# Graph attention over an image on one core: host-laid transposed and neighbour copies of x, three slots per step

## The chip, the cores and the metric

One Trainium2 chip, one of its cores. The metric is device time in microseconds of one execution, from first to last instruction with what lies around them. Engines are called PE (TensorE), DVE (VectorE), ACT (ScalarE), POOL (GpSimd) and SP (SyncE, which here issues the DMAs).

## The reference

For each of 16 images x has 256 channels and 64 x 32 pixels (n = 2048), in float32:

```
alpha = relu(bn(wa @ x)); sigma = relu(bn(ws @ x))          # 32 channels each
att   = softmax(where(spatial 8-neighbours, alpha^T sigma, NEG))   # n x n
h_s   = x @ att^T
Gc    = x @ x^T                                              # 256 x 256
catt  = softmax(where(|c - d| == 1, Gc, NEG))                # two entries per row
h_p   = catt @ x
out   = (1 - gama) * x + gama * elu(h_s + h_p)
```

So each pixel attends to its eight neighbours, and each channel takes a softmax-weighted sum of the channel below and the one above.

## The kernel before, in words

**Tiles.** Channel 2p + h lies on partition p, half h. An image is cut into four quarters of 512 pixels; one quarter is one step, 64 steps (`STEPS`) in all. A window (`WIN`) is four image rows, 128 pixels; an image has 16 of them plus half a window at the end (17 in all, `GROUPS + 1`), and a step has four (`GQ`). Three images of x are held (`xs`), two of each of `near` (the neighbour channel of each channel) and `upper` (x with pixels, the "keys", on partitions, made by transposes on PE).

**Work of an image.** `transpose_x` (L487) transposes two windows (four 128 x 128 transposes) into a PSUM bank and ACT's `move_xt` (L256) copies them to `upper`; this happens twice per step, 8 times per image. `project_query`, `project_odd`, `project_even` (L504, L514, L529) make alpha and sigma for the whole image in bank `gb`; ACT moves them with batch norm and relu. `project_odd` also transposes the last half window (L525). `gram_band` (L540) multiplies keys with keys in blocks of 32 channels, 17 groups by 4 blocks, in four parts spread over the slot q = 0 of its own image. DVE picks three bands from it (`gram_pick`), PE shifts one by a partition (`shift_gram`), and DVE and ACT make the two softmax weights (`gram_softmax_in`, `exp_gram`, `gram_softmax_out`), in slot q = 1.

**Work of a step s.** PE `scores` (L558, two steps at once, for even s); DVE `maxima` adds the mask and takes the row maximum; ACT `exp_scores` with row sums; DVE `normalise`; PE `transpose_probs` into bank `tr`; DVE `move_probs` (L387) to SBUF; ACT `weigh_own` (L295) writes catt times the own partition's neighbour, plus 1, into the two `z` banks of the step; DVE `mix_channels` (L393) adds the other neighbour from `near`; PE `z_sums` (L584, two phases of 9 products, each a pair of matmul records) adds the attention sums; ACT `exp_z`, DVE `elu_out` finish the ELU; POOL `keep_x` and `add_elu` blend with x, and SP stores. `transpose_probs` and `transpose_x` share the one bank `tr`; after the first image all projections and Gram sums share the one bank `gb`. The last three steps (from `TAIL`) are blended by DVE's `add_tail`.

**Order.** All order is written out by hand: each engine has a list of calls per slot t, and semaphores tie them. In slot t run the scores of step t, `mix_channels` of t-1, `z_sums` of t-2 and the ELU of t-3, so a step takes four slots. The projections of image b + 1 run in slots q = 1 (query), 2 (odd) and 3 (even) of image b. A projection waits until ACT has moved the one before it out of `gb`.

**DMA.** SP loads x by quarters (512 KB), and builds `near` by four SBUF-to-SBUF copies per quarter from x shifted by a partition (`build_near`, L175), after a memset on POOL. Each slot issues one x quarter two images ahead, four near copies one image ahead, and one store.

```
L508                 if b > 0:
L509                     pe.wait_ge(catt_done, b)
L517                 if b > 0:
L518                     pe.wait_ge(query_out, b + 1)
L531                 if b > 0:
L532                     pe.wait_ge(odd_out, 2 * (b + 1))
```

Of the kernel before, what the change touches and what calls it, by code (L numbers as in the profile page):

```python
# [7 lines left out]
HID = C // 8  # L8
P = 128
# [18 lines left out]
EDGE = ODD  # L28
SPREAD = 112
NEARS = 4 * 16  # L30
# [7 lines left out]
TAIL = STEPS - 3  # L38
# [3 lines left out]
def graph_attention(nc, x, w_t, vectors, constants, out):  # L42
# [12 lines left out]
    with ctx:  # L55
# [10 lines left out]
        near = [sb(f"near{j}", [P, HALF, N]) for j in range(2)]  # L66
        upper = [sb(f"upper{j}", [P, GROUPS + 1, C]) for j in range(2)]
# [31 lines left out]
        def xt_bank(b, q, i):  # L99
            return tr if b else (tr, score[0], score[1], gb)[(2 * q + i) % 4]  # L100
# [8 lines left out]
        x_in = [[sem(f"x_in{j}{q}") for q in range(QUARTERS)] for j in range(XBUFS)]  # L109
        near_in = [[sem(f"near_in{j}{q}") for q in range(QUARTERS)] for j in range(2)]  # L110
        stored = [sem(f"stored{i}") for i in range(BLENDS)]
        pads_done = sem("pads_done")
        near_zero = sem("near_zero")
# [41 lines left out]
        slots = range(-QUARTERS, STEPS + 3)  # L155
# [8 lines left out]
        def _(sp):  # L164
            def load_x(b, q):
                if b >= XBUFS:
                    s = (b - XBUFS) * QUARTERS + q
# [3 lines left out]
                    sp.wait_ge(near_in[(b - XBUFS) % 2][q], NEARS * ((b - XBUFS) // 2 + 1))  # L171
                sp.dma_start(xs[b % XBUFS][:, :, cols(q)], x_img[b][:, :, q * QN:(q + 1) * QN])\
                    .then_inc(x_in[b % XBUFS][q], 16)

            def build_near(b, q):  # L175
                sp.wait_ge(x_in[b % XBUFS][q], 16 * (b // XBUFS + 1))
                if b < 2:
                    sp.wait_ge(near_zero, b + 1)
                if b >= 2:
                    sp.wait_ge(mix_done, 2 * ((b - 2) * QUARTERS + q) + 2)  # L180
                j, signal = b % 2, near_in[b % 2][q]
                xb = xs[b % XBUFS]
                for lo, hi in ((0, SPREAD), (SPREAD, P - 1)):
                    sp.dma_start(near[j][lo + 1:hi + 1, 0, q * QN:(q + 1) * QN], xb[lo:hi, 1, cols(q)]).then_inc(signal, 16)
                    sp.dma_start(near[j][lo:hi, 1, q * QN:(q + 1) * QN], xb[lo + 1:hi + 1, 0, cols(q)]).then_inc(signal, 16)
# [14 lines left out]
            load_x(0, 0)  # L200
            for q in range(1, QUARTERS):
                load_x(0, q)
            sp.dma_start(const[:, C_BAND:], constants[:, C_BAND:]).then_inc(masks_in, 16)
            for t in slots:
                b, q = t // QUARTERS, t % QUARTERS
                if t == -3:
                    sp.wait_ge(even_done, 1)
                elif b + 1 < B:
                    first = 2 * QUARTERS + (-1 if t == -4 else t + 3 if t < 0 else 2 * t + 3)
                    sp.wait_ge(xt_done, min(first, 2 * STEPS))  # L210
                if b + 2 < B:
                    load_x(b + 2, q)
                if b + 1 < B:
                    build_near(b + 1, q)
                if real(t - 3):
                    store(t - 3)
# [4 lines left out]
        def _(pool):  # L221
            def keep_x(s):
# [3 lines left out]
                pool.wait_ge(x_in[b % XBUFS][q], 16 * (b // XBUFS + 1))  # L226
# [19 lines left out]
            for j in range(2):  # L246
                nc.gpsimd.memset(near[j][:, :, :], 0.0).then_inc(near_zero, 1)
            for t in slots:
                if real(t - 1):
                    keep_x(t - 1)  # L250
                if 0 <= t - 3 < TAIL:
                    add_elu(t - 3)

        @block.scalar
        def _(act):
            def move_xt(b, q, i):  # L256
                g = GQ * q + 2 * i
                act.wait_ge(xt_done, 2 * QUARTERS * b + 2 * q + i + 1)
                if b >= 2:
                    act.wait_ge(z_done, (b - 2) * QUARTERS + q + 1)  # L260
                nc.scalar.activation(upper[b % 2][:, g:g + 2, :],  # L261
                                     xt_bank(b, q, i)[:, :].rearrange("p (v c) -> p v c", v=2), ACT.Copy).then_inc(xt_out, 1)
# [6 lines left out]
            def move_odd(b):  # L269
                act.wait_ge(odd_done, b + 1)  # L270
                pj = projections(b)[1]
                nc.scalar.activation(key[b % 2][:, EVEN:EVEN + ODD], pj[:, 0:ODD], ACT.Relu, bias=bn[:, 7, 1:2],
                                     scale=bn[:, 6, 1:2]).then_inc(odd_out, 1)
                if b >= 2:
                    act.wait_ge(z_done, (b - 1) * QUARTERS)
                nc.scalar.activation(upper[b % 2][0:KEYS, GROUPS, :], pj[0:KEYS, EDGE:EDGE + C], ACT.Copy)\
                    .then_inc(odd_out, 1)
# [16 lines left out]

            def weigh_own(s, h):  # L295
# [9 lines left out]
            def exp_z(s, h):  # L305
                act.wait_ge(z_done, s + 1)
                if s >= TAIL + 2:
                    act.wait_ge(tail_done, 2 * (s - 2 - TAIL) + 2)
                elif s >= 2:
                    act.wait_ge(blend_done, s - 1)  # L310
# [8 lines left out]
            for q in range(QUARTERS):  # L319
                for i in range(2):  # L320
                    move_xt(0, q, i)
# [4 lines left out]
            for t in range(STEPS + 3):  # L326
                b, q = t // QUARTERS, t % QUARTERS
                for h in range(HALF):
                    if real(t - 3):
                        exp_z(t - 3, h)  # L330
                if q == 1 and 0 <= b < B:
                    exp_gram(b)
                if b + 1 < B:
                    move_xt(b + 1, q, 0)
                if q == 2 and 0 < b + 1 < B:
                    move_query(b + 1)
                if q == 3 and 0 < b + 1 < B:
                    move_odd(b + 1)
                if q == 1 and real(t):
                    exp_scores(t)  # L340
                for h in range(HALF):
                    if real(t - 1):
                        weigh_own(t - 1, h)
                if q != 1 and real(t):
                    exp_scores(t)
                if b + 1 < B:
                    move_xt(b + 1, q, 1)
                if q == 3 and b + 1 < B:
                    move_even(b + 1)

        @block.vector
        def _(dve):
# [34 lines left out]
            def move_probs(s):  # L387
                dve.wait_ge(pt_done, s + 1)
                if s >= 2:
                    dve.wait_ge(z_done, s - 1)  # L390
                nc.vector.tensor_copy(probs_t[s % 2][:, :], tr[:, :]).then_inc(pt_out, 1)  # L391

            def mix_channels(s, h):  # L393
                b, q = s // QUARTERS, s % QUARTERS
                dve.wait_ge(near_in[b % 2][q], NEARS * (b // 2 + 1))
                dve.wait_ge(product_done, 2 * s + h + 1)
                zh = z[s % 2][h]
                nc.vector.scalar_tensor_tensor(zh[:, :], near[b % 2][:, h, q * QN:(q + 1) * QN], catt[:, h, h:h + 1],  # L398
                                               zh[:, :], ALU.mult, ALU.add).then_inc(mix_done, 1)

            def elu_out(s, h):
                dve.wait_ge(ez_done, 2 * s + h + 1)
                nc.vector.scalar_tensor_tensor(elu[s % 2][:, h, :], elu[s % 2][:, h, :], 1.0, z[s % 2][h][:, :],  # L403
                                               ALU.min, ALU.max).then_inc(elu_done, 1)

            def add_tail(s, h):
                dve.wait_ge(elu_done, 2 * s + h + 1)
                dve.wait_ge(keep_done, s + 1)
                nc.vector.scalar_tensor_tensor(blend[s % BLENDS][:, h, :], elu[s % 2][:, h, :], vec[:, V_GAMA:V_GAMA + 1],
# [46 lines left out]
            for t in slots:  # L456
                b, q = t // QUARTERS, t % QUARTERS
                if q == 1 and 0 <= b < B:
                    gram_softmax_in(b)
                for h in range(HALF):  # L460
                    if real(t - 3):
                        elu_out(t - 3, h)
                for h in range(HALF):
                    if TAIL <= t - 3 < STEPS:
                        add_tail(t - 3, h)
                if real(t):
                    maxima(t)
                if q == 1 and 0 <= b < B:
                    gram_softmax_out(b)
                if real(t - 1):  # L470
                    move_probs(t - 1)
                if q == 1 and 0 <= b < B:
                    normalise(t)
                for h in range(HALF):
                    if real(t - 1):
                        mix_channels(t - 1, h)
                if q == 0 and 0 <= b < B:
                    gram_pick(b)
                if q != 1 and real(t):
# [3 lines left out]
        def _(pe):  # L483
# [3 lines left out]
            def transpose_x(b, q, i):  # L487
                xb = xs[b % XBUFS]
                pe.wait_ge(x_in[b % XBUFS][q], 16 * (b // XBUFS + 1))
                k, to = 2 * QUARTERS * b + 2 * q + i, xt_bank(b, q, i)  # L490
                if b > 0:
                    pe.wait_ge(xt_out, k)
                    if i == 1 and k > 2 * QUARTERS + 1:
                        pe.wait_ge(pt_out, k // 2 - QUARTERS)
                elif k >= 4:
                    pe.wait_ge(xt_out, k - 3)
                for v in range(2):
                    at0 = (GQ * q + 2 * i + v) * WIN
# [212 lines left out]
```

## Time and profile before

| | us |
|---|---|
| median of the two runs | 463.58 (457.96 and 469.20) |
| the profiled execution | 462.44 |
| its span, first to last instruction | 460.6 |
| busy: PE, DVE, ACT, POOL | 426.9, 351.0, 339.7, 296.2 |
| mean granted PE clock | 0.966 |
| HBM read, written | 34.00 MB, 33.55 MB |

A busy time is the union of an engine's instructions; overlapping ones count once. PE's weight loads have an own row (PEld) and lie under its matmuls. In the chain of waits each line is a piece of the work that ended last, and a piece's length there is the time from its start to the start of the next; in a timeline it is the time to the end of its last instruction, which may lie behind the next one's start. A DMA share is the mean over 16 engines.

### The profile page before, as it was taken

The page shows a single profiled execution, that of the slowest core. Times are in us where ns is not written, and L with a number is a line of the kernel's source. Part 1 is how long each engine was busy: PE and PEld are TensorE (multiplying, and loading weights), DVE is VectorE, ACT ScalarE, POOL GpSimd, SP SyncE. Part 2 cuts the span into 40 slices and gives each one's busy share as a digit, 9 for nine tenths or more (in the row PEclk, how much of TensorE's full clock was granted, in tenths as well). Part 3 has the DMA queues.
Part 4 walks back from the last instruction along what each step waited for, and adds up shares of the span by engine and source line. Part 5 has one row for each costly group of instructions (what it writes and reads, how often), then busy time and mean ns, then how long its engine had stood idle before and what let it go on. Part 6 is the DMA issues. An engine that isn't in the chain of part 4 may idle for free.

```text
span 460.6 us, 18206 instructions
## 1 busy us (share of the span) xinstructions
PE 426.9 (93%) x7120; PEld 322.4 (70%) x7120; DVE 351.0 (76%) x1138; ACT 339.7 (74%) x980; POOL 296.2 (64%) x198
## 2 busy tenths in 40 slices
PE   7849999998999999999999989998999999999774
PEld 3426867677686777777676767767777786767764
DVE  1145878877888897888788877886778887897895
ACT  5446778685877978787887868685786868788561
POOL 5301676577587667867686767867568577776770
PEclk9969999999999999999999999999899999999976
DMA  7694688687787978877887868777587787846223
GB/s 221 184 259 134 203 248 251 197 259 212 238 250 233 273 215 269 246 225 221 252 268 226 258 207 255 240 231 240 161 261 233 236 236 248 270 147 215 109 108 123
DMA packets 55750, 102.05 MB, mean 222 GB/s; under 512 B 6256, under 2 KB 6640, under 8 KB 55664
## 3 DMA queue, kind: packets, MB, share of 16 engines
q1 hardware_dynamic: 55376, 100.81, 71.1%
q8 instruction: 57, 0.93, 0.9%
q14 instruction: 29, 0.24, 0.2%
q10 hardware_dynamic: 288, 0.07, 0.1%
HBM read 34.00 MB, written 33.55 MB: 147 GB/s over the span
## 4 chain that ended last, share of the span: by engine, by line
PE 74%; DVE 16%; issue 3%; DMA 3%; ACT 2%; SPq 1%; DVEq 0%; ACTq 0%
PE z L485 26%; PE gb L485 20%; PE tr L500 13%; PE score L485 7%; PE tr L581 6%; DVE elu L403 4%; DMA x<-x_dram 3%; DVE score L374 2%; DVE probs L383 2%; DVE probs_t L391 2%; PE gb L525 1%; DVE neg_max L374 1%; DVE gb L418 1%; DVE band L414 1%; ACT score L288 1%
## 5 line engine op out<-in xcount | busy, mean ns | idle before, releaser
L485 PE MATMUL z<-probs_t,upper 64*128 64x128 f32 (+1 forms) x2304 | 177.0, 288 | 2.2 <-issue 2.0
L485 PEld LDWEIGHTS z<-probs_t,upper 64*128 64x128 f32 x2304 | 158.7, 194 | 22.2 <-issue 20.8
L239 POOL TENSOR_TENSOR blend<-elu,blend 128x1024 f32<-128x1024 f32 x61 | 144.3, 2366 | 9.4 <-POOL elu L235 0.5
L229 POOL TENSOR_SCALAR blend<-x,mix 128x1024 f32<-128x1024 f32 x64 | 72.1, 1127 | 101.8 <-DMA out_dram<-blend 101.7
L403 DVE SCALAR_TENSOR_TENSOR elu<-elu,z 128x512 f32<-128x512 f32 x128 | 82.0, 682 | 37.2 <-ACT elu L311 37.1
L288 ACT ACTIVATE score<-score,neg_max 128x128 f32<-128x128 f32 x256 | 86.8, 339 | 26.9 <-DVE neg_max L374 26.9
L261 ACT ACTIVATE upper<-tr 128x512 f32<-128x512 f32 x122 | 73.2, 600 | 39.5 <-PE tr L500 38.7
L311 ACT ACTIVATE elu<-z 128x512 f32<-128x512 f32 x128 | 69.8, 604 | 41.8 <-PE z L485 41.8
L235 POOL TENSOR_SCALAR elu<-elu,vec,mix 128x1024 f32<-128x1024 f32 x61 | 72.9, 1196 | 35.1 <-DVE elu L403 35.1
L398 DVE SCALAR_TENSOR_TENSOR z<-near,catt,z 128x512 f32<-128x512 f32 x128 | 89.7, 745 | 0.0
L500 PE MATMUL tr<-const,x 128*128 128x128 f32 x488 | 78.9, 285 | 10.4 <-DVE probs_t L391 6.0
L374 DVE CUSTOM_DVE_ANT_0 score<-score,const 128x128 f32<-128x128 f32 x256 | 66.5, 321 | 26.5 <-PE score L485 26.5
L302 ACT ACTIVATE z<-x,catt 128x512 f32<-128x512 f32 x128 | 83.8, 697 | 2.2 <-DVE elu L403 2.2
L500 PEld LDWEIGHTS tr<-const,x 128*128 128x128 f32 x488 | 54.1, 145 | 38.3 <-issue 33.4
L485 PE MATMUL gb<-x,wt 128*32 128x512 f32 (+2 forms) x720 | 65.9, 484 | 3.4 <-DMA x<-x_dram 3.4
L288 ACT ACTIVATION_READ_ACCUMULATOR score<-score,neg_max 128x1 f32 x256 | 53.0, 207 | 0.0
L581 PE MATMUL tr<-const,probs 128*128 128x128 f32 x256 | 42.4, 289 | 3.8 <-DVE probs L383 2.7
L383 DVE TENSOR_TENSOR probs<-score,row_inv 128x512 f32<-128x512 f32 x64 | 44.2, 691 | 2.2
L391 DVE COPY probs_t<-tr 128x512 f32<-128x512 f32 x64 | 43.8, 685 | 1.3 <-PE tr L581 1.2
L485 PE MATMUL score<-key,query 32*64 32x128 f32 x1024 | 35.3, 274 | 3.1 <-DVE probs L383 2.4
L485 PEld LDWEIGHTS gb<-x,wt 128*32 128x32 f32 x720 | 19.0, 110 | 26.2 <-issue 12.0
L485 PE MATMUL gb<-upper 128*32 128x33 f32 (+1 forms) x2176 | 33.6, 198 | 3.5 <-issue 2.9
(64 smaller groups left out, 257.6 us busy)
## 6 DMA issues: line engine op xcount, KB each, us to landing
x<-x_dram SPq DMA_DIRECT2D x64, 512.0 KB, 6.0
out_dram<-blend SPq DMA_DIRECT2D x61, 512.0 KB, 4.6
near<-x SPq DMA_DIRECT2D x128, 224.0 KB, 4.4
near<-x SPq DMA_DIRECT2D x128, 30.0 KB, 4.1
out_dram<-blend SPq DMA_DIRECT2D x6, 256.0 KB, 2.0
const<-constants_dram SPq DMA_DIRECT2D x1, 243.5 KB, 8.0
const<-constants_dram SPq DMA_DIRECT2D x1, 128.0 KB, 2.2
wt<-w_dram ACTq DMA_DIRECT2D x1, 64.0 KB, 2.7
```

Of the source, the lines that this page charges most:

```text
L229: nc.gpsimd.tensor_scalar(blend[s % BLENDS][:, :, :], xs[b % XBUFS][:, :, cols(q)], mix[:, 0:1], 0.0 if s < TAIL else mix[:, 1:2], ALU.mul ...
L235: nc.gpsimd.tensor_scalar(elu[s % 2][:, :, :], elu[s % 2][:, :, :], vec[:, V_GAMA:V_GAMA + 1], mix[:, 1:2], ALU.mult, ALU.add).then_inc(ga ...
L239: nc.gpsimd.tensor_tensor(blend[s % BLENDS][:, :, :], elu[s % 2][:, :, :], blend[s % BLENDS][:, :, :], ALU.add).then_inc(blend_done, 1)
L261: nc.scalar.activation(upper[b % 2][:, g:g + 2, :], xt_bank(b, q, i)[:, :].rearrange("p (v c) -> p v c", v=2), ACT.Copy).then_inc(xt_out, 1)
L288: last = nc.scalar.activation(at, at, ACT.Exp, bias=neg_max[s % 2][:, v:v + 1], scale=-1.0, accum_out=row_sum[s % 2][:, v:v + 1])
L302: nc.scalar.activation(z[s % 2][h][:, :], xs[b % XBUFS][:, 1 - h, cols(q)], ACT.Identity, scale=catt[:, h, 1 - h:2 - h], bias=1.0).then_in ...
L374: last = nc.vector.tensor_tensor_reduce(at, at, mask, -1.0, TOP, ALU.add, ALU.min, neg_max[s % 2][:, v:v + 1])
L398: nc.vector.scalar_tensor_tensor(zh[:, :], near[b % 2][:, h, q * QN:(q + 1) * QN], catt[:, h, h:h + 1], zh[:, :], ALU.mult, ALU.add).then_ ...
L403: nc.vector.scalar_tensor_tensor(elu[s % 2][:, h, :], elu[s % 2][:, h, :], 1.0, z[s % 2][h][:, :], ALU.min, ALU.max).then_inc(elu_done, 1)
L485: return nc.tensor.matmul(o, l, r, start=start, stop=stop, skip_group_check=True, **kw)
L500: last = nc.tensor.transpose(to[:, v * C + h * P:v * C + (h + 1) * P], xb[:, h, at0:at0 + WIN], ident)
L581: last = nc.tensor.transpose(tr[:, v * P:(v + 1) * P], probs[s % 2][:, v, :], ident)
```

## The change

The host hands over two more arrays: `x_t`, the keys of windows 2 and 3 of each quarter and of the last half window, with pixels on partitions (9 x 256 floats per partition and image), and `x_near`, for each channel its neighbour on the other partition, by quarters.

- `near` is loaded from `x_near`, one DMA of 512 KB per quarter; the four SBUF copies, POOL's memset and `near_zero` go.
- x is loaded by halves of an image (1 MB), keys by two pieces (512 and 640 KB) per image. `upper` becomes `turned` (windows 0 and 1 of a quarter, still transposed by PE) and `loaded`; `by_key` picks between them. `transpose_x` and `move_xt` run once per step, five steps ahead; the edge transposes and their move go.
- In slot t run scores and `mix_channels` of step t, `transpose_probs`, `move_probs` and `z_sums` of t-1, the ELU of t-2. `move_probs` is now ACT's. `TAIL` starts one step later.
- Projections run in the order odd, query, even (slots q = 0, 1, 2), query in front of that slot's `z_sums`. The Gram band of image b + 1 runs in one piece in slot q = 3 of image b, its softmax in q = 0.
- SP waits in each slot for the scores, the transposed probabilities and the first z phase before it issues.

Core of the diff:

```
+        def by_key(b, g):
+            at = g // GQ * 2 + g % 2
+            return turned[b % 2][:, at, :] if g % GQ < 2 and g < GROUPS else loaded[b % 2][:, at, :]
...
+            def load_near(b, q):
                 if b >= 2:
                     sp.wait_ge(mix_done, 2 * ((b - 2) * QUARTERS + q) + 2)
+                sp.dma_start(near[b % 2][:, q, :, :], x_near[b, q]).then_inc(near_in[b % 2][q], 16)
+            def load_by_key(b, i):
+                if b >= 2:
+                    sp.wait_ge(z_done, (b - 2) * QUARTERS + 2 * i + 2)
+                part = slice(4 * i, 4 * i + 4 + i)
+                sp.dma_start(loaded[b % 2][:, part, :], x_t[b][:, part, :]).then_inc(loaded_in[b % 2][i], 16)
...
+            load_x(0, 0)
+            load_x(0, 1)
+            load_by_key(0, 0)
+            load_by_key(0, 1)
+            sp.dma_start(const[:, C_BAND:], constants[:, C_BAND:]).then_inc(masks_in, 16)
+            sp.wait_ge(xt_done, QUARTERS)
+            load_x(1, 0)
+            sp.wait_ge(even_done, 1)
+            load_near(0, 0)
+            load_x(1, 1)
...
+            for t in range(STEPS + 2):
+                if real(t):
+                    sp.wait_ge(score_done, t - t % 2 + 2)
+                    if t > 0:
+                        sp.wait_ge(pt_done, t)
                 if b + 1 < B:
+                    load_near(b + 1, q)
+                if t > 0 and real(t):
+                    sp.wait_ge(z_half, t)
+                if q % 2 == 0 and b + 2 < B:
+                    load_x(b + 2, q // 2)
+                if q == 1 and b + 1 < B:
+                    load_by_key(b + 1, 1)
+                if q == 3 and b + 2 < B:
+                    load_by_key(b + 2, 0)
+                if real(t - 2):
+                    store(t - 2)
...
 ACT, slot t
+                if q == 3 and ahead:
+                    move_even(b + 1)
+                exp_z(t - 2, h)
+                if q == 0 and b < B:
+                    exp_gram(b)
+                move_probs(t - 1)
+                if q == 1 and ahead:
+                    move_odd(b + 1)
+                weigh_own(t, h)
+                exp_scores(t)
+                move_xt((t + 5) // QUARTERS, (t + 5) % QUARTERS)
+                if q == 1 and ahead:
+                    move_query(b + 1)
...
 DVE, slot t
+                if q == 0 and b < B:
+                    gram_softmax_in(b)
+                elu_out(t - 2, h)
+                if q == 0 and b < B:
+                    gram_softmax_out(b)
+                maxima(t)
+                if q == 3 and ahead:
+                    gram_pick(b + 1)
+                mix_channels(t, h)
+                normalise(t)
...
 PE
             def project_query(b):
+                    pe.wait_ge(odd_out, b + 1)
             def project_odd(b):
+                for i in range(2):
+                    pe.wait_ge(x_in[b % XBUFS][i], 16 * (b // XBUFS + 1))
+                    pe.wait_ge(catt_done, b)
             def project_even(b):
+                    pe.wait_ge(query_out, b + 1)
+            def gram_band(b):
+                pe.wait_ge(xt_out, QUARTERS * (b + 1))
+                if b > 0:
+                    pe.wait_ge(even_out, b + 1)
+                for i in range(2):
+                    pe.wait_ge(loaded_in[b % 2][i], 16 * (b // 2 + 1))
...
 PE, slot t
+                transpose_probs(t - 1)
+                if q % 2 == 0 and real(t):
+                    scores(t)
+                if q == 1 and ahead:
+                    project_query(b + 1)
+                if q == 3 and ahead:
+                    gram_band(b + 1)
+                z_sums(t - 1, 0)
+                transpose_x((t + 5) // QUARTERS, (t + 5) % QUARTERS)
+                z_sums(t - 1, 1)
+                if q == 0 and ahead:
+                    project_odd(b + 1)
+                if q == 2 and ahead:
+                    project_even(b + 1)
+                if q == 3 and ahead:
+                    shift_gram(b + 1)
```

The guards `if real(...)` around single calls are left out in the last three lists.

## Rows read from the trace of the kernel before

**Rows 1.** Window: from:to, length, busy us (count) PE PEld DVE ACT POOL, PEclk, DMA share, GB/s.
```profile
60.40:406.00 345.60, 335.27 (x5757) 255.40 (x5758) 279.12 (x904) 270.92 (x785) 241.83 (x156) 0.99 0.78 238
```

**Rows 2.** Chain of waits through one image: start us, us, what.
```profile
141.09 1.85 PE gb L485 x16
142.95 0.59 PE tr L500 x4
143.53 1.03 PE score L485 x32
...
145.15 1.25 PE z L485 x18
146.41 1.00 PE gb L485 x16
...
151.87 1.22 PE gb L485 x16
...
155.61 0.39 PE gb L485 x32
...
160.24 0.63 PE gb L485 x40
...
167.06 0.98 PE gb L485 x5
```

**Rows 3.** Timeline of ACT in the next image: start us, us, line, tiles.
```profile
170.69 1.30 ACT L302 ACTIVATE z<-x,catt 128x512 f32<-128x512 f32 x2
171.92 0.33 ACT L288 ACTIVATE score<-score,neg_max 128x128 f32<-128x128 f32 x1
...
173.20 0.22 ACT L288 ACTIVATION_READ_ACCUMULATOR score<-score,neg_max 128x1 f32 x1
...
175.44 1.09 ACT L311 ACTIVATE elu<-z 128x512 f32<-128x512 f32 x2 [0.66 <-PE z L485]
176.41 0.60 ACT L261 ACTIVATE upper<-tr 128x512 f32<-128x512 f32 x1
176.89 0.58 ACT L272 ACTIVATE key<-gb,bn 128x256 f32<-128x256 f32 x1
```

**Rows 4.** Timeline of DVE in that image.
```profile
167.04 0.69 DVE L383 TENSOR_TENSOR probs<-score,row_inv 128x512 f32<-128x512 f32 x1
167.65 1.40 DVE L398 SCALAR_TENSOR_TENSOR z<-near,catt,z 128x512 f32<-128x512 f32 x2
...
188.39 0.17 DVE L423 TENSOR_TENSOR gb<-gb,const 128x3 f32<-128x3 f32 x1
...
188.94 1.27 DVE L403 SCALAR_TENSOR_TENSOR elu<-elu,z 128x512 f32<-128x512 f32 x2
190.13 0.29 DVE L374 CUSTOM_DVE_ANT_0 score<-score,const 128x128 f32<-128x128 f32 x1
...
191.08 0.15 DVE L433 TENSOR_REDUCE pair_sum<-gb 128x2 f32<-128x4 f32 x1
...
191.56 0.69 DVE L391 COPY probs_t<-tr 128x512 f32<-128x512 f32 x1
```

**Rows 5.** Window at the start, HBM loads only.
```profile
5.00:10.00 5.00, 3.55 (x21) 2.04 (x19) 0.32 (x2) 2.49 (x6) 4.55 (x2) 1.00 1.00 350
```

**Rows 6.** Chain of waits: x of image 0, and z of the first and last steps.
```profile
3.22 8.00 DMA x<-x_dram
...
41.54 1.25 PE z L485 x18
...
453.45 1.34 PE z L485 x18
```

**Rows 7.** Timeline of PE around its longest stall in mid-kernel.
```profile
319.88 0.25 PE L485 MATMUL gb<-upper 64*32 64x33 f32 x3 [1.49 <-issue]
320.06 2.36 PE L485 MATMUL z<-probs_t,upper 64*128 64x64 f32 x18
```

**Rows 8.** Window after that stall, with the granted clock.
```profile
320.00:322.00 2.00, 2.00 (x20) 1.96 (x19) 1.46 (x5) 0.00 (x0) 1.53 (x1) 0.53 0.15 55
```

More of the change, by code:

```diff
@@ L65, in graph_attention @@
         xs = [sb(f"x{j}", [P, HALF, N + 4 * W]) for j in range(XBUFS)]
-        near = [sb(f"near{j}", [P, HALF, N]) for j in range(2)]
-        upper = [sb(f"upper{j}", [P, GROUPS + 1, C]) for j in range(2)]
+        near = [sb(f"near{j}", [P, QUARTERS, HALF, QN]) for j in range(2)]
+        turned = [sb(f"turned{j}", [P, GROUPS // 2, C]) for j in range(2)]
+        loaded = [sb(f"loaded{j}", [P, LOADED, C]) for j in range(2)]
         const = sb("const", [P, C_ALL])
@@ L270, in move_odd @@
                 act.wait_ge(odd_done, b + 1)
[L271 to L277, printed above, removed]
+                nc.scalar.activation(key[b % 2][:, EVEN:EVEN + ODD], projections(b)[1][:, 0:ODD], ACT.Relu,
+                                     bias=bn[:, 7, 1:2], scale=bn[:, 6, 1:2]).then_inc(odd_out, 1)
             def move_even(b):
@@ L293, in exp_gram, with move_probs @@
                 nc.scalar.activation(powers, gram_d[:, :, :], ACT.Exp).then_inc(gram_exp, 1)
+            def move_probs(s):
+                act.wait_ge(pt_done, s + 1)
+                if s >= 2:
+                    act.wait_ge(z_done, s - 1)
+                nc.scalar.activation(probs_t[s % 2][:, :], tr[:, :], ACT.Copy).then_inc(pt_out, 1)
             def weigh_own(s, h):
@@ L319, in _ @@
             for q in range(QUARTERS):
-                for i in range(2):
-                    move_xt(0, q, i)
+                move_xt(0, q)
             act.wait_ge(bn_done, 1)
@@ L325, in _ @@
             move_even(0)
-            for t in range(STEPS + 3):
+            move_xt(1, 0)
+            for t in range(STEPS + 2):
                 b, q = t // QUARTERS, t % QUARTERS
+                ahead = b + 1 < B
+                if q == 3 and ahead:
+                    move_even(b + 1)
                 for h in range(HALF):
-                    if real(t - 3):
-                        exp_z(t - 3, h)
-                if q == 1 and 0 <= b < B:
+                    if real(t - 2):
+                        exp_z(t - 2, h)
+                if q == 0 and b < B:
                     exp_gram(b)
-                if b + 1 < B:
-                    move_xt(b + 1, q, 0)
-                if q == 2 and 0 < b + 1 < B:
-                    move_query(b + 1)
[L337 to L349, printed above, removed]
+                if real(t - 1):
+                    move_probs(t - 1)
+                if q == 1 and ahead:
+                    move_odd(b + 1)
+                for h in range(HALF):
+                    if real(t):
+                        weigh_own(t, h)
+                if real(t):
+                    exp_scores(t)
+                if t + QUARTERS + 1 < STEPS:
+                    move_xt((t + 5) // QUARTERS, (t + 5) % QUARTERS)
+                if q == 1 and ahead:
+                    move_query(b + 1)
         @block.vector
@@ L455, in _ @@
             dve.wait_ge(masks_in, 16)
-            for t in slots:
+            gram_pick(0)
+            for t in range(STEPS + 2):
                 b, q = t // QUARTERS, t % QUARTERS
-                if q == 1 and 0 <= b < B:
+                ahead = b + 1 < B
+                if q == 0 and b < B:
                     gram_softmax_in(b)
                 for h in range(HALF):
[L461 to L465, printed above, removed]
+                    if real(t - 2):
+                        elu_out(t - 2, h)
+                    if TAIL <= t - 2 < STEPS:
+                        add_tail(t - 2, h)
+                if q == 0 and b < B:
+                    gram_softmax_out(b)
                 if real(t):
                     maxima(t)
[L468 to L473, printed above, removed]
-                for h in range(HALF):
[L475 to L479, printed above, removed]
+                if q == 3 and ahead:
+                    gram_pick(b + 1)
+                for h in range(HALF):
+                    if real(t):
+                        mix_channels(t, h)
+                if real(t):
                     normalise(t)
@@ L521, in project_odd @@
                         odd = xb[:, h, q * QN + 2 * W:(q + 1) * QN + 2 * W].rearrange("p (v m) -> p v m", m=WIN)[:, :, 0:KEYS]
-                        mm(pj[q * HID:(q + 1) * HID, 0:ODD], wt[:, h, HID:], odd,
-                           h == 0, h == HALF - 1, tile_position=(0, q * HID))
-                for h in range(HALF):
-                    last = nc.tensor.transpose(pj[0:KEYS, EDGE + h * P:EDGE + (h + 1) * P],
-                                               xb[:, h, GROUPS * WIN:GROUPS * WIN + KEYS], ident)
+                        last = mm(pj[q * HID:(q + 1) * HID, 0:ODD], wt[:, h, HID:], odd,
+                                  h == 0, h == HALF - 1, tile_position=(0, q * HID))
                 last.then_inc(odd_done, 1)
@@ new lines, in _ @@
+            gram_band(0)
+            pe.wait_ge(even_out, 1)
+            for i in range(2):
+                for h in range(HALF):
+                    last = mm(z[i][h][:, :], zeros_b[:, 0:P], zeros_b[:, :], True, True)
+            last.then_inc(z_open, 1)
+            transpose_x(1, 0)
+            shift_gram(0)
+            for t in range(STEPS + 1):
+                b, q = t // QUARTERS, t % QUARTERS
+                ahead = b + 1 < B
+                if real(t - 1):
+                    transpose_probs(t - 1)
+                if q % 2 == 0 and real(t):
+                    scores(t)
+                if q == 1 and ahead:
+                    project_query(b + 1)
+                if q == 3 and ahead:
+                    gram_band(b + 1)
+                if real(t - 1):
+                    z_sums(t - 1, 0)
+                if t + QUARTERS + 1 < STEPS:
+                    transpose_x((t + 5) // QUARTERS, (t + 5) % QUARTERS)
+                if real(t - 1):
+                    z_sums(t - 1, 1)
+                if q == 0 and ahead:
@@ L658, in _ @@
-                if q == 0 and 0 <= b < B:
-                    shift_gram(b)
+                if q == 3 and ahead:
+                    shift_gram(b + 1)
 def shape_constants():
```

190 lines of the change are left out of this document (60 added, 130 removed).

## The prediction

> **What bounds the kernel now.** I read the busy times by window first, then the chain of waits, then the timelines of the single engines. Between 60 and 406 us [rows 1] TensorE (PE) is busy 335.3 of 345.6 us, 97%; VectorE (DVE) 279.1, ScalarE (ACT) 270.9, GpSimd (POOL) 241.8; the DMA engines are 78% busy at 238 GB/s, and the granted clock is 0.99. The chain of waits agrees: within one image [rows 2] it runs from one PE group straight to the next. The image starts with `project_query` at 141.09 and the next one at 167.06: 25.97 us for four steps. The starts in the same rows give each group's price on PE, start to next start: four transposes 0.59, a pair of steps' scores 1.03, a z phase (18 matmul records) 1.25, query 1.85, odd 1.00, even 1.22, Gram parts three times 0.39 and once 0.63. Before: 8 x 1.25 z, 8 x 0.59 for x, 4 x 0.59 for the probabilities, 2 x 1.03 scores, 4.07 projections, 1.80 Gram, and some 0.5 for the edge transposes and the shift: 25.5 of the 25.97. PE is the bound; only less PE work, or a better chain behind it, can shorten a step.
>
> **PE work removed.** `transpose_x` is issued once per step and no longer twice: 4 x 0.59 = 2.36 us per image. The two edge transposes go, about 0.25. The Gram band keeps its 136 matmul records, 1.8 in one run. New PE work per image: 10.0 + 2.36 + 2.36 + 2.06 + 4.07 + 1.75 + 0.25 (shift, estimate) = 22.9 us, 3.1 less than an image takes now. Were that all, a step would take 5.7 us for 6.5.
>
> **What is late next.** In place of four slots per step (scores at t, mix at t+1, sums at t+2, ELU at t+3) the sums now follow the scores by one slot and the ELU by two. So I follow one image through the new orders. ACT rows [rows 3], start to next start: `exp_z` pair 0.97 (done after 1.09), a PSUM move of 512 columns 0.48 (done 0.60), `move_odd` 0.45 (0.58), `weigh_own` pair 1.23 (1.30), `exp_scores` 1.4 (1.5). DVE [rows 4]: normalise 0.2 + 0.69, mix pair 1.40, softmax_in 0.55 (0.63), ELU pair 1.19, maxima 0.95, softmax_out 0.48. `move_probs` goes from DVE to ACT, where it replaces one of the two x moves: ACT's image stays near 20 us, DVE's falls by 4 x 0.61 to some 19; POOL's step (1.12 + 1.2 + 2.4, about 4.7) is unchanged. None of the three is the bound by work. By order they are. With zero at the end of z in slot q=3, and 0.03 to 0.1 us for a hand-over:
> - q=0: step t-1's normalise ends at 0.56, so the transposes start at 0.66 though PE was free at 0.18 (0.48 idle). DVE runs softmax_in to 1.03, both ELUs to 2.22, softmax_out; the weights are ready at 2.78, and ACT, which has waited since about 1.9, runs weigh to 4.04 and exp to 5.5, DVE the normalise to 6.46. PE: scores, z, x transposes, z to 5.37, odd to 6.37.
> - q=1: transposes from 6.56 (0.19 idle), done 7.22; ACT moves them and then odd, done 8.31. `project_query` waits for `odd_out` and stands ahead of z in PE's queue: it starts at 8.41, 1.26 us idle, with both z phases, the next ELU and so the next exp queued behind it. z ends at 13.4.
> - q=2: z waits 0.15 for `move_probs`; z ends 18.3, even 19.5.
> - q=3: ACT has `move_even` ahead of `exp_z`, so both wait for the end of even; Gram waits for it, 0.24 idle. DVE then does ELU, maxima, gram_pick, mix and normalise, the last done 0.56 after z, at 25.2 + 0.56, where the walk began.
> PE's idle time is 0.48 + 0.19 + 1.26 + 0.15 + 0.24 = 2.3, and 22.9 + 2.3 = 25.2 us per image, 6.3 per slot. Most of the 3.1 us is given back as waits for ACT. Bounds: 22.9 if the order costs nothing; 26.8 if PE waits another 0.4 in every slot, as a PSUM read or a hand-over that the old order hid.
> The kernel now is also slower than its steady image: its steps from first to last z take (454.8 - 42.8)/63 = 6.54 [rows 6], 0.05 above 6.49, although the last image has less work per step; single stalls such as the one in [rows 7] make it up. I keep 0.1 per slot for such stalls: 6.4.
>
> **DMA.** Per image x is 2.10 MB, out 2.10, near 2.10 and keys 9 x 128 x 256 x 4 = 1.18: 7.47 MB where there were 6.3, with 12 issues for 24. Now 238 GB/s at 0.78 busy [rows 1] is 305 GB/s at full share; HBM loads alone reach 350 [rows 5], which I take, since no copy inside SBUF is left. So 7.47 MB cost 21 to 22 us (24.5 by 305), under 25.2. A near piece is issued four slots ahead of its use, an x half two to three, so a late one is hidden as long as the engines keep up. SP's new waits (`score_done`, `pt_done`, `z_half`) hold behind them the stores of step t-2, of which four are buffered; I cost them at nothing. If the queues are full, that cover is gone at once.
> The Trainium skill (DMA: Bandwidth & Descriptors, "Where 436 GB/s comes from") speaks against this part: HBM transfers are bound at about 358 GB/s by the HBM side, transfers inside SBUF at 435, and the change moves all neighbours from the second kind to the first. By it 7.47 MB would be an estimated 20.9 us, still hidden. The trace doesn't show the gap this way round: the mixture with SBUF copies is the slower one.
>
> **Start and end.** The start is mostly loading: the last x piece is issued at 3.2 and lands 11.2 [rows 6]. Halves land together a little earlier, 10.4; two quarters of transposes then take 1.2, projections 4.1, Gram 1.8 in one run (it needs 1.2 MB of keys, which lie behind x: in by 13), four opening matmuls 1.1, transposes, shift: 19.5. Slot 0 takes 5.6 (scores, softmax, maxima, exp, normalise), slot 1 6.5, and I add 2 for a slow clock after the idle time there: the first step's z ends at 33.5 and not at 42.8 [rows 6], where the old order needed x of image 1 early, behind near copies. 59 slots x 6.4 = 377.6; the last four steps, without work ahead, 22 at 5.5; from the last z to the end 5.8 as now. 33.5 + 377.6 + 22 + 5.8 = 438.9 span. The profiled execution has 1.9 us around its span (462.44 for 460.6), so 440.8; it stands 1.1 us under the median of the two runs, 463.58. I say 440.
>
> **Rivals.**
> - Clock. After a stall of 1.49 us in gb [rows 7] the clock falls to its half, 1.2 GHz (0.53 in the window at 320, [rows 8]); a z phase takes 2.36 for 1.25, and two phases and small groups make it 2.9 us longer. The gap at q=1 is 1.26 us with transposes and 0.19 of waiting in front, nearly that. Each drop costs 2.9 where PE sets the chain. For: it is just under the one case that fell. Against: many shorter stalls here fell nowhere (mean 0.99, [rows 1]). Once per image: 440 + 16 x 2.9 = 486; it decides for slower from 12 drops on. With five to eleven drops it is 455 to 472, no change.
> - PE stays the bound, that is the ACT chain has more play than my walk: 5.8 a slot, 33.5 + 342 + 22 + 7.7 = 405. For: the busy sums. Against: `odd_out` ahead of query is a hard order, two hand-overs long.
> - The DMA engines are full. If HBM reads and stores together reach only 281 GB/s, an image takes 26.6 us, 6.65 a slot: 33.5 + 392 + 28 = 454 and, with x late at its start, to 465. For: stretches of share 1 exist now. Against: rows 5.
>
> **Chances.** My forecast (428 to 454) 0.55; PE bound (below 428) 0.12; few clock drops 0.10 and full DMA 0.09, both within 2%; a clock drop in nearly each image, slower, 0.14. So faster by over 2% 0.67, same 0.19, slower 0.14; 2% is about what a measurement of this kernel tells from no change. The range, 422 to 468, leaves out most of the PE-bound case and the full clock case.
>
> **What would show it.** Right: PE's busy share falls to about 90% mid-kernel; query waits about 1.3 us for ACT's odd move in each image; ACT waits for the softmax weights at q=0; image period near 25.5; DMA share 0.85 to 0.9; z of step 0 ends near 33. Wrong: waits for DMA of x or near; clock below 0.95 in the middle; a period under 24 or over 26.5.

## The result and the profile after

The changed kernel takes 487.91 us (479.04 to 501.06, 11 runs) against 461.13 for the kernel before (10 runs): a ratio of 1.048, 95% interval 1.042 to 1.054. It is slower, where 440 was forecast. The ratio compares only the fast runs of both kernels, which is why it is below the ratio of the medians, 1.058. The profiled execution took 492.92 us, its span is 491.1.

The page after: busy times, granted clock and DMA share in 40 slices, queues, HBM traffic and two DMA issues.

```profile
PE 420.3 (86%) x6832; PEld 322.4 (66%) x6832; DVE 313.6 (64%) x1072; ACT 341.2 (69%) x964; POOL 291.7 (59%) x198
...
PEclk8989799999679997976989769997999999689785
DMA  8798788988569896866888768897877889456223
...
q1 hardware_dynamic: 40256, 119.93, 74.0%
q8 instruction: 54, 0.88, 0.8%
...
HBM read 86.43 MB, written 33.55 MB: 244 GB/s over the span
...
x<-x_dram SPq DMA_DIRECT2D x32, 1024.0 KB, 7.5
near<-x_near_dram SPq DMA_DIRECT2D x64, 512.0 KB, 5.3
```

PE's busy time fell by only 7 us against the table of before, although some 3 us of work per image are gone: the clock row has 6s and 7s all along it. The mean clock is 0.883 for 0.966, so 2 x 0.117 x 491 = 115 us were spent at 1.2 GHz, where it was 31. Everything planned of the DMAs came: HBM reads of 86 MB, x in pieces of 1 MB. Nearly the same window as [rows 1], and then PE's waits over the whole execution (us in total, times, longest us):

```profile
60.40:400.00 339.60, 299.89 (x5076) 232.20 (x5070) 227.24 (x779) 248.48 (x710) 219.29 (x142) 0.91 0.80 261
```

```profile
PE gb L493 <- ACT key L289: 17.1, 15, 1.1
PE z L493 <- issue: 16.8, 6, 4.0
...
PE gb L493 <- issue: 11.7, 19, 4.3
...
PE tr L589 <- DVE probs L399: 7.3, 11, 1.1
```

The wait for ACT's odd move is the predicted one, 1.14 us per image. But the two rows released by "issue", which is a wait for nothing that the profile shows, sum to 28.5 us with up to 4.3 us at once; before, such waits on PE summed to 5.8 us, the longest that of [rows 7]:

```profile
PE gb L485 <- issue: 2.9, 3, 1.5
```

PE is busy 88% of the window, near the forecast 90%, but its clock there is 0.91, under the 0.95 that the prediction named as a sign of being wrong. The chain of waits through two neighbouring images:

```profile
143.24 0.57 ACT key L289
...
143.85 1.92 PE gb L493 x16
...
168.91 1.92 PE gb L493 x16
...
178.77 1.21 PE gb L493 x16
...
180.77 1.48 PE gb L493 x126
...
184.10 0.97 PE z L493 x13
185.07 2.38 issue
187.45 0.49 PE z L493 x4
...
190.66 2.32 PE z L493 x18
```

From query to query the first image takes 25.06 us ([rows 2]: 25.97), within 0.2 of the walk. The next has the Gram run at 180.77, a stall of 2.38 us at 185.07 in the z phase behind it, and then z phases of 2.32 for 1.25; its next query is at 198.73, an image of 29.8 us. Another such place on PE's timeline, and the windows behind it:

```profile
121.22 0.32 PE L493 MATMUL gb<-turned 128*32 128x33 f32 x14 [0.20 <-issue]
...
122.17 0.52 PE L493 MATMUL gb<-loaded 128*32 128x33 f32 x23
...
123.18 0.27 PE L493 MATMUL z<-probs_t,loaded 64*128 64x128 f32 x1
127.47 1.01 PE L493 MATMUL z<-probs_t,loaded 64*128 64x128 f32 x6 [4.02 <-issue]
```

```profile
123.00:125.00 2.00, 0.45 (x8) 0.26 (x5) 1.93 (x12) 1.80 (x8) 1.82 (x2) 1.00 0.99 353
125.00:127.00 2.00, 0.00 (x0) 0.00 (x0) 1.65 (x4) 0.47 (x4) 2.00 (x2) 1.00 0.68 263
128.00:130.00 2.00, 2.00 (x15) 1.55 (x13) 0.00 (x0) 0.12 (x1) 0.00 (x0) 0.50 0.20 29
```

The Gram run goes from 121.22 to about 122.63, 1.4 us; 18 records (loads and products) later PE stops for 4.02 us, and the granted clock is at half behind it. From the query at 58.94 to the one at 437.46, over 13 images, the mean period is 29.1 us, above the 26.5 that the prediction named as the other sign of being wrong. These 378.5 us are 52.7 more than 13 times 25.06. The stalls themselves make 24 of them, and the clock was at half for some 75 us of the stretch, in eight pieces of 3.4 to 13.7 us, behind the stalls; the other 29 us are, as an estimate, what these cost.

What PE lacks there are instructions. The page's queue q8 moves instructions: 54 packets, 0.88 MB, that is 16 KB each. In the trace's packet records, by the timeline's zero, the packet before the stall's end starts at 125.03, takes 0.95 and ends at 125.98; PE goes on at 127.47. At the stall that ends at 216.13 it is 213.71 to 214.59.

PE's records in the trace (loads, products and semaphore events), counted from the start in order of time, place the stalls exactly. The stall that ends at 127.47 stands behind record 3777, the one at 187.45 behind 5569, the one at 216.13 behind 6337: 193 plus 14, 21 and 24 times 256, and 14, 21 and 24 packets had come. All ten stalls over 0.5 us from 47 us on fit this. In the nine runs that have PE waits for "issue" of 0.3 us or more, all 79 of them stand at such a boundary (in four of the runs the count is one record short), and each ends 1.2 to 1.6 us after the end of a packet. So a packet is a block of 256 of these records, and PE stalls where it has used up one block before the next has come.

The Trainium skill (Runtime: NRT & Kernel Launch, "Instruction fetch mechanics") says that an engine refills its instructions in blocks of 16 KiB, 256 of them, over a DMA queue of its own while it runs the block before, and calls the cost mostly hidden. The block size agrees with the trace, 256 records per packet; "hidden" does not: the Gram run is 272 instructions in 1.4 us, and PE stalled up to 4.3 us at its boundaries.

This also tells which images stall. From 47 us on the packet of the next block starts on average 1.9 us after PE began the block before it, at most 4.4, and needs 0.9 to 1.9 us. The eight stalls over 1 us end blocks of records in which 176 to 251 of the 256 records are Gram's; PE used these up in 1.75 to 3.85 us, and the packets started 2.0 to 4.4 us after the block's start. In four other such blocks the packet started 0.5 to 1.6 us after it, and PE waited 0.6 us at most. Where the boundary falls near the middle of the run, each block holds 122 to 150 Gram records and lasts 5.3 us or more, and no wait is over 0.6 us.

### The profile page after: what moved, and what is told of

It reads as the page before. It is cut to its first block, busy times and chain, and to the rows that moved or that the text cites. A ratio compares the mean times of both kernels' runs of the same rounds, so it can differ in the third digit from the quotient of the medians.

```text
span 491.1 us, 17231 instructions
## 1 busy us (share of the span) xinstructions
PE 420.3 (86%) x6832; PEld 322.4 (66%) x6832; DVE 313.6 (64%) x1072; ACT 341.2 (69%) x964; POOL 291.7 (59%) x198
## 4 chain that ended last, share of the span: by engine, by line
PE 59%; issue 13%; ACT 12%; DVE 12%; DMA 3%; SPq 0%; ACTq 0%
PE z L493 30%; PE gb L493 14%; PE tr L507 7%; DVE elu L414 6%; ACT elu L328 4%; PE score L493 4%; PE tr L589 4%; DMA x<-x_dram 3%; ACT query L284 2%; ACT score L301 2%; ACT key L289 2%; ACT probs_t L312 2%; DVE probs L399 2%; DVE score L390 1%; DVE z L408 1%
## 5 line engine op out<-in xcount | busy, mean ns | idle before, releaser
L493 PE MATMUL z<-probs_t,turned 64*128 64x64 f32 (+1 forms) x1216 | 138.8, 318 | 9.0 <-issue 5.5
L493 PEld LDWEIGHTS z<-probs_t,turned 64*128 64x128 f32 x1216 | 109.0, 211 | 43.9 <-issue 34.0
L493 PE MATMUL z<-probs_t,loaded 64*128 64x128 f32 (+1 forms) x1088 | 98.7, 301 | 11.3 <-issue 11.3
L493 PEld LDWEIGHTS z<-probs_t,loaded 64*128 64x128 f32 x1088 | 89.9, 218 | 11.9 <-issue 11.9
L493 PE MATMUL gb<-x,wt 128*32 128x256 f32 (+2 forms) x720 | 65.1, 480 | 20.2 <-ACT key L289 17.1
L279 ACT ACTIVATE turned<-tr 128x512 f32<-128x512 f32 x61 | 36.7, 602 | 50.0 <-PE tr L507 50.0
L589 PE MATMUL tr<-const,probs 128*128 128x128 f32 x256 | 45.2, 303 | 7.4 <-DVE probs L399 7.3
L507 PE MATMUL tr<-const,x 128*128 128x128 f32 x244 | 46.3, 319 | 2.9 <-DMA x<-x_dram 2.9
L312 ACT ACTIVATE probs_t<-tr 128x512 f32<-128x512 f32 x64 | 38.4, 600 | 11.2 <-PE tr L589 10.7
L589 PEld LDWEIGHTS tr<-const,probs 128*128 128x128 f32 x256 | 30.0, 153 | 24.0 <-DVE probs L399 18.7
```

The source lines that it names most:

```text
L493: return nc.tensor.matmul(o, l, r, start=start, stop=stop, skip_group_check=True, **kw)
L507: last = nc.tensor.transpose(to[:, v * C + h * P:v * C + (h + 1) * P], xb[:, h, at0:at0 + WIN], ident)
L589: last = nc.tensor.transpose(tr[:, v * P:(v + 1) * P], probs[s % 2][:, v, :], ident)
```

## The experiments

Times are medians; a ratio is to the kernel before, run beside it, with its 95% interval. "Queue depth" is the first theory: the fetch stands behind queued data. "Instruction supply" is the second: the dense run uses up its instructions too fast. "Rival 2" is the prediction's clock rival.

**x by quarters, one per slot.**

```
-                if q % 2 == 0 and b + 2 < B:
-                    load_x(b + 2, q // 2)
+                if b + 2 < B:
+                    load_quarter(b + 2, q)
```

> Changed kernel, x loaded by quarters again, one per slot, in place of a half in every second slot; all else the same. Theory (queue depth): PE's stalls without a semaphore are late instruction fetches that stand behind 2 to 2.5 MB of queued data at the end of slot q=2; with at most 1.5 to 1.7 MB per slot the longest falls from 4.3 us to 2 or less, the clock drops become few (mean above 0.94) and the time is 450 to 468. Rival 1 (row size: the fetch shares an engine with 4 KB rows in turn): near and keys keep theirs, x has 2 KB: a part of the gain, 472 to 482. Rival 2 (the 1.14 us gap before the query drops the clock): 488, no change.

488.7 us, 1.059 (1.043 to 1.075). A miss: PE's largest such waits are still these.

```profile
PE z L497 <- issue: 17.9, 7, 3.9
PE gb L497 <- issue: 13.2, 20, 3.8
```

Less data queued at the end of slot q = 2 doesn't help.

**Rows of 2 KB in place of 4.**

```
+                for q in (2 * i, 2 * i + 1):
+                    sp.dma_start(xs[...][:, :, cols(q)], x_img[b][:, :, q * QN:(q + 1) * QN])
...
+                for h in range(HALF):
+                    sp.dma_start(near[b % 2][:, q, h, :], x_near[b, q][:, h, :])
```

> Changed kernel, same bytes issued at the same places, but each x half as two DMAs and each near piece as two DMAs, so that their rows are 2 KB and not 4 KB. Queue depth: as the changed kernel, 482 to 492, stalls up to 4 us. Rival 1 (row size): stalls near those of before (1.5 us), 450 to 465. Rival 2 (gap): 488.

491.6 us, 1.065 (1.049 to 1.082), again with long stalls: rival 1 falls.

```profile
PE z L495 <- issue: 17.6, 7, 4.5
PE gb L495 <- issue: 11.5, 20, 4.5
```

**near not loaded again.**

```
-                if b + 1 < B:
+                if b + 1 < 2:
                     load_near(b + 1, q)
```

> Changed kernel with near loaded for the first two images only and used again in all later ones (the neighbour products of images 2 to 15 use wrong data): 29 of 120 MB less. Queue depth: no stall over 1.5 us, clock above 0.95, 430 to 445 (image period 25.1 us). Rival 1: fewer large rows, so also faster, 440 to 465. Rival 2 (gap): the gap of 1.14 us stays in each image, clock near 0.89, 480 to 490.

467.9 us, 1.017 (1.002 to 1.032). Traffic matters, but stalls of up to 3.5 us remain with a quarter of it gone, and the time is above the ranges of both DMA readings, so queue depth alone falls too:

```profile
PE gb L493 <- issue: 9.9, 18, 3.5
PE z L493 <- issue: 9.6, 7, 2.5
```

**Query behind the first z phase.**

```
-                if q == 1 and ahead:
-                    project_query(b + 1)
...
                     z_sums(t - 1, 0)
+                if q == 1 and ahead:
+                    project_query(b + 1)
```

> Changed kernel with the query projection of slot q=1 moved behind the first z phase, so that PE doesn't wait for the odd move with nothing issued. Queue depth: the gap shrinks from 1.14 to about 0.5, 0.5 us less per image, but the fetch stalls and clock drops stay: 478 to 486. Rival 2 (gap causes the drops): drops go, clock above 0.95, 445 to 460. Rival 1: as queue depth.

483.8 us (no interval could be given), mean clock 0.900 in the profiled run: the gap before the query isn't what drops the clock. The profiles of these runs had the long stalls in or just behind the Gram run of slot q = 3 nearly every time, which led to the next theory: the run uses up a block before the next one is there.

**Gram cut in three.** PE's order in slot q = 3 up to the second z phase:

```
                 gram_band(b + 1, 0)
                 z_sums(t - 1, 0)
                 gram_band(b + 1, 1)
                 transpose_x(...)
                 gram_band(b + 1, 2)
                 gram_band(b + 1, 3)
```

> Changed kernel with the Gram band of slot q=3 cut in three: part 0 ahead of z, part 1 between z and the x transposes, parts 2 and 3 behind them. New theory (instruction supply): PE takes the run's 136 records, two instructions each, in 1.5 us; an instruction block of 16 KB is then used up before the next has come, and the wait ends about 1.1 us after the fetch's packet. Cutting the run stretches a block by about 2 us: stalls over 1 us fall from 8 or 9 to 5 or fewer, their sum from 29 us to under 18, time 465 to 478. Queue depth alone: no change, 482 to 492. Rival 2 (gap before the query): 488.

The 1.1 us after the fetch's packet are 1.2 to 1.6 us by the timeline's zero. The "issue" stalls did fall, to 13.0 us in all, and yet it takes 518.0 us, 1.111 (1.100 to 1.122). PE's timeline and the windows of one image:

```profile
226.85 0.71 PE L493 MATMUL z<-probs_t,turned 64*128 64x64 f32 x8 [0.96 <-ACT probs_t L312]
...
230.09 0.29 PE L493 MATMUL gb<-turned 128*32 128x33 f32 x11 [0.50 <-issue]
...
233.75 0.66 PE L591 MATMUL tr<-const,probs 128*128 128x128 f32 x4 [1.45 <-DVE probs L399]
234.34 1.98 PE L493 MATMUL score<-key,query 32*64 32x128 f32 x32
```

```profile
232.00:234.00 2.00, 0.55 (x4) 0.46 (x5) 1.93 (x7) 1.08 (x2) 0.04 (x1) 1.00 0.80 304
234.00:236.00 2.00, 2.00 (x36) 1.75 (x34) 1.79 (x7) 0.85 (x3) 0.47 (x1) 0.58 0.09 34
```

Gram now ends later, DVE picks its bands later, and mix and normalise behind that on DVE: PE waits 0.96 for the moved probabilities, 0.50 for instructions and 1.45 for the normalise in this one image, and the clock falls. The clock fell in nearly every image. In the next one PE waits 0.96 us for the moved probabilities and 1.46 for the normalise, with no wait for "issue" over 0.2 us, and the clock falls at 265.1 (0.50 in the window from 266 to 268). So waits for semaphores come with a lower clock too; the time forecast from the stalls alone was wrong by 40 us.

**Gram by one block of 128.**

```
-                    for blk in range(P // HID):
-                        mine, other = blk * HID, P + blk * HID - 1
-                        last = mm(gb[mine:mine + HID, 0:BAND], ...)
+                    last = mm(gb[:, 0:BAND], keys[:, 0:P], keys[:, P - 1:P - 1 + BAND], g == 0, g == GROUPS)
```

> Changed kernel with the Gram band as one product of 128 x 129 per group in place of four of 32 x 33: 34 records for 136, the same result. PE and DVE pay for it: some 2.4 us for 1.5 on PE and 0.6 us more in picking the bands. Instruction supply: the long stalls in slot q=3 go, their sum is under 10 us, clock above 0.95, 445 to 462. Queue depth alone: the stalls stay (2 to 4 us in half of the images) and the time is 490 to 500 through the added work. Rival 2 (gap): clock stays near 0.89, 488 to 500.

471.4 us, 1.017 (1.009 to 1.025). No stall above 0.21 us is left and the mid-kernel clock is 1.00, but the run costs 4.11 us (chain of waits), not 2.4; each image takes 27.36 us. The mechanism held, the price did not.

```profile
155.51 4.11 PE gb L493 x33
...
182.86 4.11 PE gb L493 x33
```

**The same with the query edit.**

> Both edits in the changed kernel: the wide Gram product and the query projection behind the first z phase. Instruction supply: as the wide product alone less 0.5 us per image, 440 to 455, ahead of the kernel before. Queue depth alone: 485 to 495.

466.3 us, 1.010 (1.005 to 1.014): too slow by the same price, and 0.46 us per image better than without the query edit.

**The kernel before with its Gram parts in one run.** Its DMAs stay.

```
-                if own:
-                    gram_band(b, 0)
...
+                if own:
+                    for part in range(QUARTERS):
+                        gram_band(b, part)
                 z_sums(t - 2, 1)
```

> Kernel before with its four Gram parts put together in front of the second z phase of slot q=0; its DMAs are unchanged. Instruction supply: stalls of 2 us and more appear in slot q=0 in a third or more of the images and with them clock drops; 468 to 480, the run alone makes the kernel before slower. Queue depth (the changed kernel's added loads are needed): stalls stay at 1.5 us or less, 458 to 466.

491.4 us, 1.057 (1.050 to 1.065), more than expected: this one edit makes the kernel before as slow as the changed one, with none of the added loads. PE's waits for "issue", 17.6 us in all for 5.8, and the mid-kernel window (clock 0.94 for 0.99):

```profile
PE gb L485 <- issue: 13.1, 7, 3.0
PE z L485 <- issue: 2.4, 1, 2.4
...
PE tr L500 <- issue: 2.1, 1, 2.1
```

```profile
60.40:400.00 339.60, 318.09 (x5241) 243.79 (x5233) 252.61 (x816) 247.12 (x719) 218.21 (x142) 0.94 0.72 221
```

**Two blocks of 64, with and without the query edit.**

```
+BLOCK = P // 2
+BAND = BLOCK + 1
...
-                    for blk in range(P // HID):
+                    for blk in range(P // BLOCK):
```

> Changed kernel with the Gram band by two blocks of 64 channels alone. Instruction supply: no long stalls, image period 25.2 to 25.6, 436 to 450; the difference to the changed kernel (488) is what the stalls and their clock drops cost.

> Changed kernel with the Gram band by two blocks of 64 channels (68 records of 64 x 65, the same result) and the query projection behind the first z phase. Instruction supply: 136 instructions over some 2.2 us leave no stall above 1 us; the run costs about 2 us less than the single wide block (4.2 us measured there), so the image period is 24.8 to 25.3 and the time 430 to 445, ahead of both kernels. If two blocks of 64 do not run side by side, the run is 4.3 us long and the time 466. If half the instructions are still too dense, stalls of 1 to 3 us stay in a few images: 450 to 462.

444.6 us, 0.960 (0.953 to 0.967), and 438.5 us, 0.942 (0.933 to 0.950): both faster than the kernel before and inside the ranges of instruction supply. The window and PE's waits of the one without the query edit:

```profile
60.40:400.00 339.60, 316.93 (x4780) 243.91 (x4780) 257.27 (x873) 278.16 (x799) 246.61 (x160) 1.00 0.88 291
```

```profile
PE gb L494 <- ACT key L290: 17.1, 15, 1.1
PE tr L590 <- DVE probs L400: 6.6, 16, 1.6
PE gb L494 <- issue: 3.0, 15, 0.2
```

The 15 waits for the odd move are all there, at a clock of 1.00 in this window: the clock rival, as I had placed it, is refuted. 0.2 us is the longest "issue" wait, and the shortest block of 256 records from 47 us on lasts 6.5 us, where it was 1.75. Its image takes 25.48 us; with the query edit it is 25.02, between starts of the query in the chain:

```profile
159.67 1.85 PE gb L494 x16
...
170.20 2.35 PE gb L494 x68
...
184.69 1.85 PE gb L494 x16
...
209.71 1.85 PE gb L494 x16
```

**The kernel before with two blocks of 64.**

> Kernel before with the Gram band by two blocks of 64. Its seven stalls (5.9 us) and one mid-kernel clock drop (2.9 us) go, PE has 0.3 to 0.6 us more Gram work per image: 452 to 462. If this is within 1% of the changed kernel with the same edit, the rest of the change brings nothing; instruction supply with the walk of the prediction says the changed one is 3 to 5% ahead.

470.5 us, 1.015 (1.007 to 1.023), a miss of 8 us on the wrong side. All its stalls are gone, but each image takes 27.04 us for 25.97: there PE is the bound and pays the dearer Gram band in full (its four parts take 2.76 us for 1.80 in the chain); in the changed order PE's waits absorb about half of it (25.48 for 25.06, where the run takes 2.35 for 1.48). With this edit in both, the changed kernel is 5.5% ahead, which is what the rest of the change brings.

**No loads after the first images** (near and keys are cut off in the same way as x).

```
-                if q % 2 == 0 and b + 2 < B:
+                if q % 2 == 0 and b + 2 < XBUFS:
                     load_x(b + 2, q // 2)
...
```

> Changed kernel, Gram in one run as there, that loads x for the first three images and near and keys for the first two only and uses them again later (images 3 to 15 are computed from wrong data); stores stay, 34 of 120 MB plus some 16 are moved. It tells how the stall splits between the dense run and the DMA traffic in front of the fetch. If the run alone makes the stalls: as many as in the changed kernel (7 to 10 over 1 us), 2 us long at most, clock 0.93 to 0.96, 445 to 460. If the fetch is late only through queued data: no stall over 1 us, image period 25.1, 430 to 440. If both: a few stalls of 0.3 to 1.5 us, sum under 10 us, 432 to 447.

463.7 us, 1.008 (1.001 to 1.014), over the range of each reading:

```profile
60.40:400.00 339.60, 305.25 (x5432) 234.13 (x5434) 243.22 (x833) 266.51 (x762) 237.13 (x153) 0.95 0.21 80
```

```profile
PE z L493 <- issue: 8.4, 4, 2.3
PE gb L493 <- issue: 7.6, 18, 2.9
```

With a DMA share of 0.21 six stalls over 1 us remain, up to 2.9. So the dense run makes stalls by itself, and traffic adds to them: 16 us in all here, 19.5 without near, 29 with everything. The packet records show how: the next block's packet starts on average 0.9 us after PE began a block, at most 3.7, where it was 1.9 and 4.4 with all loads. In time, by the ratios (1.048, 1.008, 0.960), the changed kernel stands 41 us above its version with two blocks of 64; 19 of them go with the loads and 22 stay. That version also pays 0.42 us per image for its dearer band, so rather 29 stay.

## Why the prediction was wrong

- The working part by part held. Removed work and the walk: 25.2 us per image forecast, 25.06 in an image without a stall. Query's wait for the odd move: 1.26 forecast, 1.14. The first step's last z phase ended at 34.5 for 33.5. DMA: the engines are not full; without stalls the share is 0.88 at 291 GB/s, an estimated 331 at full share, near the 350 taken. The Trainium skill (DMA: Bandwidth & Descriptors, "Where 436 GB/s comes from") gives 358 GB/s as the limit of HBM transfers. The trace of the changed kernel doesn't agree: near its start, before any store, its loads from HBM move 415 GB/s:

```profile
28.00:32.00 4.00, 2.86 (x28) 1.05 (x29) 1.42 (x2) 3.59 (x12) 0.00 (x0) 0.97 1.03 415
```

- The step that failed is one sentence: "I keep 0.1 per slot for such stalls". I carried the stalls of before over as a constant, 6 us, where the change gathers the 136 Gram records into one run; that run was costed by its PE time alone ("1.8 in one run"; 1.4 measured). It brought 29 us of fetch stalls, and half clock behind them for another 29 us or so, in place of the 6.4 us that the sum holds for 64 slots. With half as many instructions in the run the same kernel takes 444.6, within 1.1% of the 440, and that time still holds 16 times 0.42 us for the dearer band.
- The clue stood in [rows 7]: the stall there lies inside the Gram part, released by "issue". I read it as a price and not as a place.
- The clock rival had the right consequence (a slower kernel by half clock) and the wrong cause: its 1.14 us gap drops nothing. Its price of 2.9 us per drop was too small as well: eight stretches at half clock cost some 29 us, 3.6 each, since behind a stall of 3 to 4 us the clock stayed at half for up to 13.7 us, two slots.
- The rival of full DMA engines is refuted by the run without stalls; "PE stays the bound" as well, since PE waits for ACT in each image.
- Open: what sets the moment at which a block's packet starts. Traffic delays it by 1 us on average, but it still varies by over 3 us without loads, and neither row size nor the spread of x changed the stalls. No run moved the block boundaries alone.

## What to carry to other kernels

Look at "issue" waits in a PE timeline by place: a stretch of many short products can use up instructions faster than they are fetched, and gathering such work into one run costs more than its busy time shows. To test it, count PE's records between such waits, and see how long the shortest stretch of 256 lasts: 6.5 us was long enough here, under 5 us often was not. Half as many products of twice the width removed the stalls in both kernels, at 0.9 us more PE work per image; it paid in time only where PE had slack for them. After a change that makes PE wait, follow the granted clock: a stall's price is the stall and what runs at half clock behind it.

## What the runs showed of the hardware that I had not expected

- PE's instructions arrive by DMA in blocks of 16 KB, 256 records each (0.9 to 1.9 us of packet time in the changed kernel). All 79 "issue" waits of 0.3 us or more in nine runs stand at a block's boundary, and PE goes on 1.2 to 1.6 us after a packet's end. With 272 instructions in 1.4 us the eight long waits are 1.7 to 4.3 us; with 136 in 2.3 us none is over 0.2 us.
- The whole band by two products side by side on 64 columns takes 0.87 us more than by four on 32 columns (2.35 for 1.48 us in the chain), by one on 128 columns 2.6 us more (4.11).
- HBM loads alone reached 415 GB/s over 4 us in the changed kernel; loads and stores together, in the version with two blocks of 64, 291 at a share of 0.88, an estimated 331 at full share.
- Behind PE waits of 0.96, 0.50 and 1.45 us in one image, and of 0.96 and 1.46 in the next, the clock was at half, while a wait of 1.14 us with one of 0.3 us before it came with a fall in none of 15 images of the version with two blocks of 64.
